# A three-block transformer layer on eight cores, rewritten: VectorE rounds the feed-forward weights to 8-bit grids alone, and the stages around it are reordered

**Trace summary.** How to read it: one execution, slowest core, us unless ns; L and a number is a source line. 1 busy time by engine, 2 the same in 40 slices (tenths; PEclk the granted TensorE clock), 3 DMA queues, 4 the chain that set the end, 5 groups by cost and what they waited for, 6 DMA issues and landing times.

```text
span 109.7 us, 1730 instructions; the slowest of 8 cores (107.8 to 109.7 us)
## 1 busy us (share of the span) xinstructions
PE 91.6 (84%) x574; PEld 69.7 (64%) x574; DVE 82.7 (75%) x186; ACT 53.7 (49%) x114; POOL 46.5 (42%) x59
## 2 busy tenths in 40 slices
PE   6958959888992599849739999999987998999970
PEld 2227846544260387549639959899736996569970
DVE  4677369957979998799999783699786368847861
ACT  4362954999992132617980001448702328238710
POOL 6646806279999905992650022170044000300000
PEclk9999999999999679999995999999998599999997
DMA  2798999999200000000000000000000000000002
GB/s 75 142 155 235 317 313 330 301 254 309 93 0 0 0 0 0 3 6 0 0 0 0 0 0 6 0 0 0 0 0 0 6 0 0 3 0 0 6 0 96
DMA packets 5145, 7.26 MB, mean 66 GB/s; under 512 B 656, under 2 KB 3984, under 8 KB 5136
## 3 DMA queue, kind: packets, MB, share of 16 engines
q1 hardware_dynamic: 5136, 7.15, 23.3%
HBM read 6.88 MB, written 0.26 MB: 65 GB/s over the span
## 4 chain that ended last, share of the span: by engine, by line
PE 42%; DVE 16%; DMA 12%; POOL 9%; issue 8%; ACT 6%; SPq 3%; POOLq 1%
PE bank L879 36%; DMA wfc_raw<-in_wfc 12%; PE bank L954 3%; POOL rstd L443 3%; DVE hn L703 3%; POOL probs L482 3%; SPq L383 2%; PE bank L932 2%; POOL gate_raw L434 2%; ACT wfc_hi L496 2%; ACT probs L568 2%; DVE grid L647 2%; DVE base L838 1%; DVE grid L652 1%; POOL wfc_lo L429 1%
## 5 line engine op out<-in xcount | busy, mean ns | idle before, releaser
L443 POOL TENSOR_TENSOR rstd<-veps,neg_half 128x1 f32<-128x1 f32 x10 | 6.0, 608 | 30.6 <-DVE veps L698 30.6
L932 PE MATMUL bank<-zeros_b 128*128 128x512 bf16 x60 | 18.1, 434 | 1.1 <-DVE zeros_b L662 1.1
L536 ACT ACTIVATE in_hi<-bank 128x256 fp32r<-128x256 f32 x6 | 2.3, 384 | 18.3 <-PE bank L954 18.3
L932 PEld LDWEIGHTS bank<-zeros_b 128*128 128x128 bf16 x60 | 6.1, 108 | 7.2 <-issue 2.5
L778 DVE TENSOR_REDUCE m<-bank 128x2 f32<-128x512 f32 (+1 forms) x12 | 7.4, 680 | 0.5 <-PE bank L1016 0.5
L826 DVE SCALAR_TENSOR_TENSOR wfc_raw<-bank,columns,wproj_raw 128x256 f32<-128x256 f32 x12 | 5.7, 480 | 2.0 <-ACT wproj_raw L611 1.5
L879 PE MATMUL bank<-wproj_hi,mid_hi 128*128 128x256 f32 x16 | 5.1, 336 | 2.4 <-issue 2.4
L611 ACT ACTIVATE wproj_raw<-bank,columns 128x256 f32<-128x256 f32 x12 | 5.6, 468 | 3.0 <-PE bank L879 2.9
L568 ACT ACTIVATE probs<-bank 128x512 f32<-128x512 f32 x12 | 6.5, 600 | 0.3 <-PE bank L1042 0.2
L434 POOL TENSOR_TENSOR down_raw<-down_raw,grid 128x768 f32<-128x768 f32 x2 | 3.7, 1833 | 6.5 <-DVE down_raw L656 6.5
L615 ACT ACTIVATE mid_hi<-wfc_raw 128x256 fp32r<-128x256 f32 x12 | 5.0, 414 | 2.4 <-DVE wfc_raw L826 2.4
(11 more groups left out here) (216 smaller groups left out, 291.3 us busy)
## 6 DMA issues: line engine op xcount, KB each, us to landing
wfc_raw<-in_wfc SPq DMA_DIRECT2D x1, 1024.0 KB, 13.3
wproj_raw<-in_wproj SPq DMA_DIRECT2D x1, 1024.0 KB, 17.7
gate_raw<-in_gate_w SPq DMA_DIRECT2D x1, 768.0 KB, 10.4
up_raw<-in_up_w SPq DMA_DIRECT2D x1, 768.0 KB, 14.4
down_raw<-in_down_w SPq DMA_DIRECT2D x1, 768.0 KB, 18.6
rows<-in_rows SPq DMA_DIRECT2D x1, 512.0 KB, 7.2
wqkb_raw<-in_w_qk_t SPq DMA_DIRECT2D x1, 512.0 KB, 9.9
x_in<-in_x SPq DMA_DIRECT2D x2, 128.0 KB, 2.1
```

Of the source, the lines that this page charges most:

```text
L443: pool.tensor_tensor(rstd[:, i, c:c + 1], veps[:, i, c:c + 1], neg_half[:, :], ALU.pow)\
L932: pe.matmul(bank(step, i)[:, :], zeros_b[:, :], zeros_b[:, :].unsqueeze(1).broadcast_to([P, 4, P]), start=True, stop=True)
```

**Old kernel.**

| | us |
|---|---|
| time, median of 3 runs | 112.31 |
| lowest and highest run | 111.57 and 113.49 |
| span of the profiled execution, slowest core (core 0) | 109.7 |
| spans of the 8 cores in it | 107.8 to 109.7 |
| busy in the span: PE, DVE, ACT, POOL | 91.6, 82.7, 53.7, 46.5 |
| mean granted TensorE clock, core 0 | 0.947 |

**Reference program.**

```python
x = x + attn_a(layernorm(x))   # 16 heads of 16, one shared key/value head, causal; then a GELU MLP 256-1024-256
x = x + ffn(layernorm(x))
x = x + attn_b(layernorm(x))   # one head of 256, no mask
x = x + ffn(layernorm(x))      # the same weights as above

def attn_a(x):
    h = ln(x) * g1 + b1
    q = (h @ wq + bq).reshape(B, S, 16, 16); k, v = split(h @ wkv + bkv)
    probs = softmax(causal(q @ k.T * 16 ** -0.5))
    x = (probs @ v) @ wo + bo + x
    return gelu((ln(x) * g2 + b2) @ wfc + bfc) @ wproj + bproj + x

def ffn(x):
    q8 = lambda w: w.astype(float8_e4m3fn).astype(float32)
    gate = silu((x @ q8(gate_w)) * gate_scale)
    return ((gate * ((x @ q8(up_w)) * up_scale)) @ q8(down_w)) * down_scale
```

**Patch.** The kernel's engine programs are written anew, each with an order of its own. What differs in the work:

- The 8-bit grids: VectorE takes the exponent bits from the upper 16 bits of each weight into a bfloat16 tile, multiplies that, and then subtracts and adds it on the weight, all by itself. GpSimd has no part in it. ScalarE makes the final type of gate and up, in two passes each; VectorE that of down.
- When: no grid work until the first attention is nearly over. gate is done between the steps of the second norm, up between those of the MLP, and down right behind the MLP's last split, ahead of the third norm. GpSimd takes the exponentials' masks, the lo parts of wfc and wproj, the powers of the norms and some residuals.
- Loads: wfc, wqkb and wproj ahead of gate, up and down; columns and rows by ScalarE's queue.
- wq, wkv and wo are used in plain float32, with one product in place of three, and the input of these is not split. Residuals of the first block are added on TensorE by a product with the identity, so that the norms read PSUM.
- Second attention: its query constant is added on TensorE, and VectorE's maximum comes out negated in one operation; the scores stand ahead of the value product. wv x wout is made during the fourth norm.
- 12 score tiles in three banks, probabilities in one buffer, fewer filler products (25 in place of 60).

```diff
-DVE_PREP = {"var1.1": ["wkv"], "q.0": ["gate.m0", "gate.m1", "gate.g0"], "mt.2": ["gate.s0", "gate.g1", "gate.s1"],
-            "raw.0": ["gate.c0", "up.m0", "up.g0"], "nrm.1": ["up.s0"], "ts.1": ["gate.c1"],
...
+LIFT = -1.5 * 2.0 ** 20
...
+            for name, src in (("wkv", wkv), ("wq", wq), ("wo", wo), ("wfc", wfc), ("wqkb", w_qk_t), ("wproj", wproj),
+                              ("gate", gate_w), ("up", up_w), ("down", down_w), ("wvb", w_v), ("wout", w_out_t)):
                 load(name, raw[name][:, :, :], tiles(src))
...
+            wfc_low(0)
+            for t in range(4):
+                clear_later_keys(t)
+            wfc_low(1)
+            clear_later_keys(5)
+            clear_later_keys(7)
+            pool.wait_ge(E("base2_begun"), 1)
+            pool.wait_ge(E("base1"), 1)
+            pool.tensor_tensor(base2[:, :, :], base2[:, :, :], base1[:, :, :], ALU.add).then_inc(E("base2"), 1)
...
+            variance_power(2, 0)
+            proj_low(0, 0)
+            variance_power(2, 1)
+            proj_low(0, 1)
+            proj_low(1, 0)
+            proj_low(1, 1)
+            variance_power(3, 0)
+            variance_power(3, 1)
...
+            stack(1, 1)
+            stack(3, 5)
+            round_fc(0)
+            maxima(0, 0, 0)
+            exps(0, 1)
+            maxima(1, 4, 0)
+            exps(2, 3)
+            round_fc(1)
+            maxima(2, 0, 1)
+            exps(4, 5, 6, 7, 8, 9, 10, 11)
+            act.wait_ge(E("pv"), 3)
+            act.activation(att_raw[1][:, 2 * P:], banks[7][:, 2 * P:], ACT.Copy).then_inc(E("raw1b"), 1)
+            act.activation(scratch[:, :], ident[:, 0:1], ACT.Gelu_apprx_tanh)
+            for r in range(2):
+                act.wait_ge(E("tw"), r + 1)
+                act.activation(chunk(wqk, r, 2), banks[(1, 2)[r]][:, :], ACT.Copy).then_inc(E("wqk"), 1)
+            round_fc(2)
...
+            def undo(name, c):
+                act.wait_ge(E("dropped"), EIGHT_BIT_BEFORE[name] + c + 1)
+                act.activation(chunk(raw[name], c, 2), chunk(raw[name], c, 2), ACT.Copy, scale=OVER)\
+                    .then_inc(E("over"), 1)
+                act.wait_ge(E("over"), EIGHT_BIT_BEFORE[name] + c + 1)
+                act.activation(chunk(w8[name], c, 2), chunk(raw[name], c, 2), ACT.Copy, scale=UNDO)\
+                    .then_inc(E(name), 1)
...
+            def lifted(name, c):
+                dve.wait_ge(E(f"loaded_{name}"), 16)
+                upper = chunk(raw[name], c, 2).bitcast(I16).rearrange("p (n t) -> p n t", t=2)[:, :, 1]
+                dve.tensor_scalar(lift[name][c][:, :].bitcast(I16), upper, 0x7F80, None, ALU.bitwise_and)\
+                    .then_inc(E("binade"), 1)
+                dve.wait_ge(E("binade"), EIGHT_BIT_BEFORE[name] + c + 1)
+                dve.tensor_scalar(lift[name][c][:, :], lift[name][c][:, :], LEAST_BINADE, LIFT, ALU.max, ALU.mult)\
+                    .then_inc(E("lift"), 1)
+            def lift_on(name, c):
+                dve.wait_ge(E("lift"), EIGHT_BIT_BEFORE[name] + c + 1)
+                dve.tensor_tensor(chunk(raw[name], c, 2), chunk(raw[name], c, 2), lift[name][c][:, :], ALU.subtract)\
+                    .then_inc(E("lifted"), 1)
+                dve.wait_ge(E("lifted"), EIGHT_BIT_BEFORE[name] + c + 1)
+                dve.tensor_tensor(chunk(raw[name], c, 2), chunk(raw[name], c, 2), lift[name][c][:, :], ALU.add)\
+                    .then_inc(E("dropped"), 1)
+            def undo(name, c):
+                dve.wait_ge(E("dropped"), EIGHT_BIT_BEFORE[name] + c + 1)
+                dve.tensor_scalar(chunk(w8[name], c, 2), chunk(raw[name], c, 2), OVER, UNDO, ALU.mult, ALU.mult)\
+                    .then_inc(E(name), 1)
...
+            dve.wait_ge(E("ta"), 1)
+            normalise(1, 0, 4, 0, HEADS)
+            dve.wait_ge(E("pv"), 2)
+            dve.tensor_copy(att_raw[1][:, 0:2 * P], banks[3][:, 0:2 * P]).then_inc(E("raw"), 1)
+            dve.wait_ge(E("ts"), 1)
+            dve.tensor_copy(ao[:, :, tokens(0)], blocks(banks[5][:, 0:H], KT)).then_inc(E("ao"), 1)
+            dve.wait_ge(E("ta"), 2)
+            normalise(2, 1, 6, 0, HEADS // 2)
...
+            wo_out = [banks[b][:, 0:H] for b in (0, 4)]
+            dve.wait_ge(E("wo"), 1)
+            stats(2, 0, wo_out[0])
+            dve.wait_ge(E("ta"), 3)
+            normalise(3, 1, 6, HEADS // 2, HEADS)
+            norm(2, 0, wo_out[0])
+            dve.wait_ge(E("ts"), 2)
+            dve.tensor_copy(ao[:, :, tokens(1)], blocks(banks[5][:, H:], KT)).then_inc(E("ao"), 1)
+            lift_on("gate", 0)
...
+            lift_on("up", 0)
+            middle(0)
+            lifted("up", 1)
+            middle(1)
+            middle(2)
+            lift_on("up", 1)
+            middle(3)
+            lifted("down", 0)
+            lift_on("down", 0)
+            lifted("down", 1)
+            lift_on("down", 1)
...
+            proj_out = [banks[b][:, 0:H] for b in PROJ]
+            dve.wait_ge(E("proj"), 1)
+            stats(3, 0, proj_out[0])
+            norm(3, 0, proj_out[0])
...
+                dve.tensor_reduce(nmb[:, i:i + 1], banks[(3, 0)[i]][:, 0:S], axis=AX_X, op=ALU.max, negate=True)\
+                    .then_inc(E("nmb"), 1)
...
-                    then(dve.reduce_max(mb[:, i:i + 1], bank(step, i)[:, 0:S], axis=AX_X))
-                    dve.tensor_scalar(mbc[:, i:i + 1], mb[:, i:i + 1], cq[:, i:i + 1], -(H ** -0.5), ALU.add, ALU.mult)\
-                        .then_inc(mbc_ok[i], 1)
-                    dve.wait_ge(mbc_ok[i], 1)
-                    dve.scalar_tensor_tensor(out=nmb[:, i:i + 1], in0=cq[:, i:i + 1], scalar=H ** -0.5,
-                                             in1=mbc[:, i:i + 1], op0=ALU.mult, op1=ALU.add).then_inc(sb_max[i], 1)
...
+            def head_output(i, b, first=True, last=True, residual=base1):
+                return accumulate([(banks[b][:, 0:H], ident[:, :], residual[:, i, :])]
+                                  + [(banks[b][:, 0:H], ao[:, k, tokens(i)], raw["wo"][:, k, :]) for k in range(KT)],
+                                  first=first, last=last)
+            pe.wait_ge(E("loaded_wo"), 16)
...
+            def query_constant(i):
+                o = banks[(3, 0)[i]][:, 0:S]
+                accumulate([(o, part[:, k, tokens(i)], z[:, k:k + 1].broadcast_to([P, S]))
+                            for part, z in ((in_hi, z_hi), (in_hi, z_lo), (in_lo, z_hi)) for k in range(KT)],
+                           first=False, last=False)
...
+            pe.wait_ge(E("mqk_lo"), 1)
+            pe.wait_ge(E("cur2"), 2)
+            gated(3, GU)
```

More of the change, by code:

```diff
@@ L33 @@
 NEG = -3.0e38
-UNIT = 4
 PAIRS = HEADS // 2
@@ L102 @@
-CHUNKS = {"gate": 2, "up": 2, "down": 2, "wfc": 4, "wproj": 4}
-RAW_ONLY = ("wqkb", "wvb", "wout")
+SM = (3, 4, 6)
+ST = (0, 1, 2)
+FC = (5, 6, 0, 7)
+PROJ = (1, 3)
+EIGHT_BIT_BEFORE = {"gate": 0, "up": 2, "down": 4}
+GATED_BEFORE = {3: 0, 5: MT_FF}
+GU = ((4, 2), (1, 3), (0, 7))
+GV = ((3, 0), (1, 7), (4, 2))
+DOWN = (5, 6)
 def build(nc, x, columns, rows, wq, wkv, wo, wfc, wproj, w_qk_t, w_v, w_out_t, gate_w, up_w, down_w, out):
@@ L110, in sb, with E @@
             return ctx.enter_context(nc.sbuf_tensor(name, shape, dt))
[L112 to L119, removed]
+        sems = {}
+        def E(name):
+            if name not in sems:
+                sems[name] = ctx.enter_context(nc.semaphore(name))
+            return sems[name]
         shapes = {"wq": [P, KT, H], "wkv": [P, KT, VT.stop], "wo": [P, KT, H], "wfc": [P, KT, INTER],
@@ L159, in build @@
         y = sb("y", [P, HALVES, H])
[L160 to L166, removed]
+        base1 = sb("base1", [P, HALVES, H])
+        base2 = sb("base2", [P, HALVES, H])
+        cur2 = sb("cur2", [P, HALVES, H])
+        cur3 = sb("cur3", [P, HALVES, H])
+        cur4, scaled, final = base1, y, x_in
+        base4 = sb("base4", [P, HALVES, H])
         hn = sb("hn", [P, HALVES, H])
@@ L220, in build @@
[L220 to L225, removed]
-        x_loaded, stored = halves("x_loaded"), halves("stored")
-        consts_step, consts_ok = sem("consts_step"), sem("consts_ok")
@@ new lines, in split @@
+            def split(n, i, b):
+                act.wait_ge(E(f"T_{i}"), n)
+                if i == 0:
+                    act.activation(in_hi[:, :, tokens(0)], blocks(banks[b][:, 0:H], KT), ACT.Copy)\
+                        .then_inc(E("hi_0"), 1)
+                else:
+                    act.activation(in_hi[:, 0, tokens(1)], banks[b][:, tile(0)], ACT.Copy).then_inc(E("hi_10"), 1)
+            undo("gate", 0)
+            undo("gate", 1)
+            undo("up", 0)
+            undo("up", 1)
@@ new lines, in _ @@
+            stats(3, 0, proj_out[0])
+            norm(3, 0, proj_out[0])
+            dve.wait_ge(E("proj"), 2)
+            stats(3, 1, proj_out[1])
+            split_low(3, 0)
+            norm(3, 1, proj_out[1])
+            undo("down", 0)
+            split_second(3, 7, 5)
```

(134 more changed lines are left out.)

1520 lines of the change are left out of this document (633 added, 887 removed), and 7 rows, old and new, of tables (BANK, DVE_PREP).

**Forecast.** The first half was taken as bound by the start of attention and grid work inside it, not TensorE. Gains of 3.7 + 1.5 + 0.5 = 5.7 us, less 0.7, gave 107.3 us, between 102.5 and 111.5.

**Outcome.** New time over old: 1.099, so slower.

The changed kernel takes 123.4 us (median of 4 runs, 122.3 to 124.3) against 112.8 before (4 runs, 111.6 to 113.5): 1.099 times the time, interval 1.088 to 1.110. The span of the profiled execution is 121.6 us on its slowest core, core 6, and its own time is 123.3.

The account below looks back on a forecast made before the run.

Parts of the forecast that it names:

- The MLP starts 7 us earlier: First half: exponentials some 3 us earlier, 4 to 5 us less before the output projection; MLP products near 42 us, not 49.2.
- A reading of the trace: First attention before the change: gate's grid, awaited by GpSimd and VectorE, holds the normalisation of the heads until 36.2 us.
- The grids cost 3.5 to 4 us between the MLP's start and the feed-forward: Up and down halves on VectorE, 2.9 us each, give back 3.5 to 4 of 7.5 us; feed-forward starts near 66.
- GpSimd and VectorE stretch each other: Strongest way to slower: each half of a weight takes 5 us, feed-forward starts at the lower clock; ends near 116 us.
- The lower clock costs 0.7 us: Deduction of 0.7 us from the gain, for fewer filler products and a lower clock after the wait for down.
- The second attention gains 1.5 us, the norms 0.5: Attention loses two small operations per half's maximum, value product behind scores: 1.5 us; norms lose one small operation each: 0.5.
- The feed-forwards stay bound by TensorE's products: Behind the first feed-forward's earlier start, the feed-forwards remain bound by TensorE's products.

**Why the prediction was wrong.**

The main cause of the loss is the order of the work around the second layer norm. The MLP's first product came at 54.1 us where it came at 47.0 before (medians of the eight cores), 7.1 us later, and the kernel took 10.6 us longer. GpSimd, which works through its program in order, raised the variance of that norm's first half to its power only behind two subtractions on wfc, and these wait for ScalarE to round wfc behind the exponentials; VectorE idled 5.05 us for it. The second half was normalised 5.5 us behind the first, where it was 0.9 before. And behind the gap TensorE's granted clock was 0.66 on average for 10.8 us. GpSimd's timeline (start, length, what, idle before) and then VectorE's, on core 6 of the changed kernel:

```profile
41.60 2.48 POOL L241 TENSOR_TENSOR wfc_lo<-wfc_raw,wfc_hi 128x512 fp32r<-128x512 f32 x2 [9.16 <-ACT wfc_hi L330]
44.04 0.56 POOL L220 TENSOR_TENSOR rstd<-mv,neg_half 128x1 f32<-128x1 f32 x1
```

```profile
44.63 0.54 DVE L597 TENSOR_SCALAR hn<-bank,mv,rstd 128x256 f32<-128x256 f32 x1 [5.05 <-POOL rstd L220]
```

With that one power moved ahead the kernel took 117.8 us in place of 123.4. With fillers in TensorE's gaps and the loads of columns and rows back on SyncE's queue as well it took 114.4, 9.0 us less, and every grid pass was still on VectorE. What is left of the whole change, the grids on VectorE included, is 1.6 us above the 112.8 of before (1.017 times, 1.007 to 1.027), too little to call it slower by 2%.

The grids set VectorE's pace behind the MLP's start, and limit the kernel next. With all of them left out it took 116.9 us in its undisturbed run, 6.5 less, and with the power moved as well 111.3, again 6.5 less. But the kernel before has as many of these passes on VectorE (22.6 us against 20.6), so this is not the price of the change. The table has medians of the cores in us:

| kernel | 2nd norm, first half | second half | first MLP product | 3rd norm | 4th |
|---|---|---|---|---|---|
| before | 42.8 | 43.7 | 47.0 | 64.8 | 81.3 |
| changed | 43.6 | 49.1 | 54.1 | 73.2 | 90.5 |
| power moved | 39.9 | 47.0 | 50.9 | 70.0 | 87.3 |
| grids left out (an execution of 120.0 us) | 43.5 | 49.0 | 54.4 | 65.4 | 86.3 |
| power moved, fillers, loads back | 36.4 | 43.5 | 47.6 | 66.5 | 82.1 |

- **The MLP starts 7 us earlier.** The forecast took 3 us off the start of attention and 4 to 5 off the time between the last exponential and the output projection. This is the step that failed: it came 7.1 us later. The output projection's first product was at 35.4 us, 3.1 ahead of the 38.5 of before. The forecast followed the waits of VectorE and ScalarE up to there and took the rest of the way as unchanged. It never asked where GpSimd stood, nor when the second half of the norm would be ready: on core 6 the statistics of the first half were ready at 38.5 and its normalisation began at 44.6, the second half's at 50.2, and TensorE turned that half only at 54.4, behind its residual products. Another 1.6 us went at the start: the first norm is at 7.1 us, not 5.5, and with the two loads back at 5.3. The way to what was gained was also not the one forecast. The last exponential ended at 34.5 us, not 3 us ahead of the 28.6 of before but 6 behind it. What went was the time between it and the output product: 10.3 us before (28.7 to 39.0, core 0), 0.4 after (35.6 to 36.0, core 6). A reading of the trace was off too, without harm: the mask passes that hold the normalisation of the heads until 36.2 us, from 32.5 on, are those of up and not of gate.
- **The grids cost 3.5 to 4 us between the MLP's start and the feed-forward.** From the MLP's first product to that of the feed-forward the median core took 22.7 us before and 23.6 after, 0.9 longer. This is a net size: the passes between the MLP's first product and the third norm are 13 us (core 6) in place of 8, and other work moved as well. The single passes were priced right (a tensor-tensor pass 0.96 us, a mask 0.55), so 2.8 us for half a weight. That gate's grid is free ahead of the MLP also held in the changed kernel: with the grids left out the first product came no earlier (54.4 us). VectorE's passes do pace the stretch behind it: without them it took 12.3 us to the third norm in place of 19.1.
- **GpSimd and VectorE stretch each other.** This was the way to slower that the forecast named, with 5 us for each half of a weight and 116 us in the end. It is real but small: one half of the six took 4.7 us, up's first, one took 3.4 and the other four 2.8. VectorE's timeline of the changed kernel (core 6) and then GpSimd's:

```profile
56.99 1.32 DVE L563 TENSOR_SCALAR up_lift<-up_lift 128x768 bf16<-128x768 bf16 x1
58.34 1.92 DVE L568 TENSOR_TENSOR up_raw<-up_raw,up_lift 128x768 f32<-128x768 f32 x1
...
62.82 0.36 DVE L563 TENSOR_SCALAR up_lift<-up_lift 128x768 bf16<-128x768 bf16 x1
...
65.22 0.95 DVE L568 TENSOR_TENSOR up_raw<-up_raw,up_lift 128x768 f32<-128x768 f32 x1
```

```profile
56.62 2.83 POOL L269 TENSOR_TENSOR wproj_lo<-wproj_raw,wproj_hi 128x512 fp32r<-128x512 f32 x2 [5.26 <-ACT wproj_hi L369]
```

  Two subtractions of GpSimd run from 56.62 to 59.45, and two passes of VectorE that stand beside them take 0.96 and 0.97 us more than their equals at 62.82 and 65.22. The Trainium skill, in "SBUF — State Buffer", section "Who interferes with whom", has this as a lock that is held for a whole instruction, not as shared bandwidth. The trace agrees: the subtractions end near 58.0 and 59.45 us (2.83 us for two), and each of the two passes ends about its own length behind one of these.
- **The lower clock costs 0.7 us.** Behind the gap of 5.2 us in which TensorE waits for the second norm, the granted clock was 0.66 on average, and again 0.76 in the first feed-forward, which took 10.4 us in place of 8.9. Fillers in the gaps of the changed kernel gave 2.1 us back: three times the term.
- **The second attention gains 1.5 us, the norms 0.5.** The attention did not. From the fourth to the fifth norm the median core took 13.2 us, against 12.3 before. The maximum's small operations are gone, but at the full clock TensorE makes 36 product records in 4.4 us ahead of it (core 6), the query constant's twelve wide ones among them, where it made 26 in 3.4 us before (core 2). From the start of a norm's mean and variance to GpSimd's power the chain took 0.27 us (core 6) in place of 0.36 (core 0), so about 0.1 us for each norm.
- **The feed-forwards stay bound by TensorE's products.** This held: the second took 8.2 us (core 6) in place of 8.1 (core 0).

Seen as a sum by medians of the cores: 0.7 us ahead of the second norm, 6.3 from there to the MLP's first product, 1.4 to the third norm and 0.8 in the first feed-forward. That is 9.2 of the 10.6 measured; the rest lies behind the fourth norm and in how unlike the cores are.

Why even the kernel with these mends, at 114.4 us, is not near the forecast of 107.3 has a first answer in the table: only the first half of the second norm came early, 6.5 us, and the second half came when it came before (43.5 against 43.7). Four further edits did not bring the time down to that of before. Turning the second half ahead of the residual products left the changed kernel at 123.8 us. Bringing both halves together in the changed kernel, behind GpSimd's subtractions as they were, gave 120.5; there gate's grid stood next in the chain. With the power, the loads and 19 fillers mended and TensorE's residual products and both powers moved up as well the kernel took 115.5 and 116.4 us in undisturbed runs, but the second half was then normalised 7.4 us behind the first, so that a kernel with both halves early and the mends was not measured. And with gate's grid moved into the attention 2.1 us left the stretch and the time stayed at 114.1 to 114.4. How much a better order could still bring stays open, and so do the share of the late loads by itself and the time that the kernel before would take without its grids.

**What to carry to other kernels.**

When work is moved between engines that run in order, list for each the operations that others wait for (here a power of one column) and see what stands ahead of them; a 5 us wait can come from an engine that is only 26% busy. Where a stage works in halves, follow the later half too: here one half came 6.5 us earlier and the other did not, and the stage behind them gained nothing. And when a run leaves work out, ask whether the kernel it is compared with does that work as well: 6.5 us came from leaving the grids out, yet 9.0 of the 10.6 us came back with the grids in.

**What the runs showed of the hardware.**

A plain float32 product is dearer than it looks in a list of groups. It shows as two records, each 0.24 us apart at the full clock: the three products (of 256 columns) of an output half are 6 records in 1.49 us, while products of rounded operands follow each other every 0.12 us (seven of them begin from 47.10 to 47.81 in the kernel before). So one plain product costs 0.48 us of TensorE, and the three rounded products that it replaces 0.36. The Trainium skill, "FP8 and Floating Point Precision", section "TensorE Precision Notes", has four passes for true float32; four times 0.12 is what the trace shows. At the lower of the two clocks, 1.2 GHz, the same 6 records took 2.56 us (45.72 to 48.28).

The chain of the changed kernel has the six records at the full clock:

```profile
36.00 1.49 PE bank L771 x6
```

The fillers show that here the clock follows TensorE's own work: with 5.2 us idle before, 0.66 was granted on average in the next 10.8 us, and with fillers in the same gap 0.94 in the next 11.0.
